# Batch 1's transposes moved from TensorE to the DMA in a gated cross-attention and LoRA block

### What does this kernel compute?

```python
# x (2, 512, 1024), ctx_4096 (2, 1024, 1024), all float32
def fake_quant(x, scale, zp):
    q = clip(round(x / scale + zp), 0, 255)
    return (q - zp) * scale

def xattn(x1, x2):                       # per batch: (512, 1024) @ (1024, 1024)
    return matmul(fake_quant(x1, s1, z1), fake_quant(x2, s2, z2))

def ffn(x):                              # 8 experts, rank 16
    q = x[:, 179:-1, :].mean(axis=1)
    routing = softmax(q @ router_W.T + router_b)
    base = x @ W.T + b
    t = einsum('bsd,erd->bser', x, A)
    return base + einsum('bser,eor,be->bso', t, B, routing) * 2.0

x = x + tanh(g_xattn) * xattn(layernorm(x), ctx_4096)
x = x + tanh(g_ffn) * ffn(layernorm(x))
```

### What does the change do?

For batch 1, ACT writes the normalised rows as one fp16 number (`high_rows`), and DVE writes the rest, float32 `xhat` less that, as a second (`low_rows`). Both are transposed by the DMA from the SP queue into SBUF, ACT copies the first into `xt_hi` and DVE the second into `xt_lo`, and the router's sums are taken of both. TensorE's transposes of tiles 4 to 7 are gone. The quantised rows of tiles 2 and 3 are transposed by the DMA too, issued by ACT. The lists of all engines are put in a new order; column sums and the attention of tile 4 now come ahead of most of tile 3's base products, and part of tile 4's base products comes among tile 7's attention. `xhat_rows` uses the four buffers of `raw`.

```diff
-        XQ_BY_DMA = (4, 5, 6, 7)
+        XQ_BY_DMA = (2, 3, 4, 5, 6, 7)
...
+
+
+            s = 2 * (t % 2)
+            return [raw[:, s + i // 2, :].bitcast(F16)[:, (i % 2) * D:(i % 2 + 1) * D] for i in range(4)]
+
+        def by_block(m):
+            return m.rearrange("p (k r) -> p k r", r=P)
 
         def ctx_8bit(c):
...
             def transpose_rows(t):
+                if t == TB:
+                    for i in XQ_BY_DMA:
+                        if i < TB:
+                            sp.wait_ge(xq_t_in[i], 16)
                 sp.wait_ge(xq_rows_ready, 2 * (t + 1))
                 sp.wait_ge(att_done[t - TB], NH)
                 sp.dma_start_transpose(xq_t[:, t % TB, :, :], xq_rows(t)).then_inc(xq_t_in[t], 16)
+
+            def transpose_high(t):
+                rows, _, turned, _ = xhat_rows(t)
+                sp.wait_ge(xh_ready, t - TB + 1)
+                if t >= TB + 2:
+                    sp.wait_ge(xt_hi_ready, NH * (t - 1))
+                    sp.wait_ge(q_high, sum(i in q_tiles for i in range(t - TB - 1)))
+                sp.dma_start_transpose(by_block(turned), rows).then_inc(xh_in[t - TB], 16)
+
+            def transpose_low(t):
+                _, rows, _, turned = xhat_rows(t)
+                sp.wait_ge(xl_ready, t - TB + 1)
+                if t >= TB + 2:
+                    sp.wait_ge(xt_lo_ready, NH * (t - 1))
+                    sp.wait_ge(q_low, sum(i in q_tiles for i in range(t - TB - 1)))
+                sp.dma_start_transpose(by_block(turned), rows).then_inc(xl_in[t - TB], 16)
...
             transpose_rows(4)
-            load_x(6)
-            store(1, 0)
             transpose_rows(5)
-            store(1, 1)
-            load_x(7)
             store(2, 0)
             transpose_rows(6)
             transpose_rows(7)
+            transpose_high(4)
+            transpose_low(4)
+            transpose_low(5)
+            transpose_high(5)
+            transpose_high(6)
             store(2, 1)
+            transpose_low(6)
             store(3, 0)
+            transpose_high(7)
+            transpose_low(7)
             store(3, 1)
             store(4, 0)
             store(4, 1)
...
+            def turn_rows(t):
+                act.wait_ge(xq_rows_ready, 2 * (t + 1))
+                act.dma_start_transpose(xq_t[:, t, :, :], xq_rows(t)).then_inc(xq_t_in[t], 16)
...
+            def high_rows(t):
+
+                act.wait_ge(ln2_bias_ready, t + 1)
+                if t >= TB + 2:
+                    act.wait_ge(xh_in[t - TB - 2], 16)
+                elif t == TB:
+                    act.wait_ge(ctx_u8_ready, 2 * K - 2)
+                else:
+                    for i in range(TB, T):
+                        wait_rows_taken(act, i)
+                nc.scalar.activation(xhat_rows(t)[0], x_sb[:, t % XS, :], ACT.Identity, bias=ln2_bias[:, t:t + 1],
+                                     scale=rstd[:, T + t:T + t + 1]).then_inc(xh_ready, 1)
+
+            def high_back(t):
+                act.wait_ge(xh_in[t - TB], 16)
+                act.wait_ge(p2_done, NH * (t - TB + 1))
+                nc.scalar.activation(xt_hi[:, t % TB, :, :], by_block(xhat_rows(t)[2]), ACT.Copy).then_inc(xt_hi_ready, NH)
...
             quantise_ctx(6)
+            centre_x(2)
             quantise_ctx(7)
-            centre_x(2)
+            turn_rows(2)
             piece_high(0)
+            correction(0, 0)
             centre_x(3)
-            correction(0, 0)
             correction(0, 1)
+            turn_rows(3)
             piece_high(1)
             piece_high(2)
...
 
             def ln2_norm(t):
                 dve.wait_ge(ln2_rstd, t + 1)
-                if t >= 1:
-                    dve.wait_ge(xt_ps, 2 * t)
+                if t > TB:
+                    dve.wait_ge(xl_ready, t - TB)
+                else:
+                    dve.wait_ge(xt_ps, NH * t)
                 nc.vector.tensor_scalar(xhat[:, :], x_sb[:, t % XS, :], mv[:, T + t, 0:1], rstd[:, T + t:T + t + 1],
                                         ALU.subtract, ALU.mult).then_inc(xhat_ready, NH)
+
+            def low_rows(t):
+
+                high, low, _, _ = xhat_rows(t)
+                dve.wait_ge(xhat_ready, NH * (t + 1))
+                dve.wait_ge(xh_ready, t - TB + 1)
+                if t >= TB + 2:
+                    dve.wait_ge(xl_in[t - TB - 2], 16)
+                nc.vector.tensor_tensor(low, xhat[:, :], high, ALU.subtract).then_inc(xl_ready, 1)
+
+            def low_back(t):
+                dve.wait_ge(xl_in[t - TB], 16)
+                dve.wait_ge(p2_done, NH * (t - TB + 1))
+                nc.vector.tensor_copy(xt_lo[:, t % TB, :, :], by_block(xhat_rows(t)[3])).then_inc(xt_lo_ready, NH)
+
+            def query_high(t):
+                i = q_tiles.index(t % TB)
+                dve.wait_ge(xh_in[t - TB], 16)
+                if i == 0:
+                    dve.wait_ge(q_ready, 1)
+                lo, hi = q_cols[t % TB]
+                nc.vector.reduce_sum(q_part[:, 2 * i, :], by_block(xhat_rows(t)[2])[:, :, lo:hi], AX_X).then_inc(q_high, 1)
+
+            def query_low(t):
+                i = q_tiles.index(t % TB)
+                dve.wait_ge(xl_in[t - TB], 16)
+                if i == 0:
+                    dve.wait_ge(q_ready, 1)
+                lo, hi = q_cols[t % TB]
+                nc.vector.reduce_sum(q_part[:, 2 * i + 1, :], by_block(xhat_rows(t)[3])[:, :, lo:hi],
+                                     AX_X).then_inc(q_low, 1)
 
             def query_part(t, h):
...
             def query(b):
-                dve.wait_ge(q_parts, parts_until(b * TB + TB - 1, NH - 1))
-                nc.vector.reduce_sum(q_sum[:, :], q_part[:, :, :].rearrange("p j k -> p k j"),
-                                     AX_X).then_inc(q_ready, 1)
+
+                if b == 0:
+                    dve.wait_ge(q_parts, parts_until(TB - 1, NH - 1))
+                    terms = q_part[:, 0:len(q_tiles), :]
+                else:
+                    dve.wait_ge(q_high, len(q_tiles))
+                    dve.wait_ge(q_low, len(q_tiles))
+                    terms = q_part[:, :, :]
+                nc.vector.reduce_sum(q_sum[:, :], terms.rearrange("p j k -> p k j"), AX_X).then_inc(q_ready, 1)
...
             ln2_stats(4, 1)
+            final(3, 0)
+            row_constant(7)
+            ln2_coef(4)
+            ln2_norm(4)
+            correct_x(6, 1)
+            correct_x(7, 0)
+            correct_x(7, 1)
+            final(3, 1)
+            low_rows(4)
             attention_out(5, 0)
-            correct_x(5, 1)
-            ln2_norm(4)
-            row_constant(6)
-            final(3, 1)
-            correct_x(6, 0)
-            correct_x(6, 1)
             ln2_stats(5, 0)
             attention_out(5, 1)
+            ln2_stats(5, 1)
             attention_out(6, 0)
-            ln2_stats(5, 1)
-            xt_low(4, 0)
-            row_constant(7)
+            low_back(4)
+            ln2_stats(6, 0)
+            ln2_coef(5)
+            attention_out(6, 1)
             ln2_norm(5)
-            xt_low(4, 1)
-            ln2_stats(6, 0)
-            attention_out(6, 1)
-            xt_low(5, 0)
-            correct_x(7, 0)
-            correct_x(7, 1)
-            query_part(5, 0)
+            low_rows(5)
             ln2_stats(6, 1)
             attention_out(7, 0)
+            ln2_coef(6)
+            ln2_norm(6)
             attention_out(7, 1)
-            ln2_norm(6)
+            low_back(5)
+            query_high(5)
+            low_rows(6)
             ln2_stats(7, 0)
-            query_part(5, 1)
-            xt_low(5, 1)
-            xt_low(6, 0)
...
             base(2, 0, halfk, K)
-            base(3, 0, 0, halfk)
             base(2, 1, 0, halfk)
             base(2, 1, halfk, K)
+            column_sums()
             lora_up(2, 0)
+            lora_up(2, 1)
+            base(3, 0, 0, halfk)
+            attend_half(4, 0, 0)
+            attend_half(4, 0, 1)
             base(3, 0, halfk, K)
-            attend_half(4, 0, 0)
-            column_sums()
-            lora_up(2, 1)
-            attend_half(4, 0, 1)
+            attend_half(4, 1, 0)
+            attend_half(4, 1, 1)
+            base(3, 1, 0, halfk)
             lora_up(3, 0)
-            base(3, 1, 0, halfk)
-            attend_half(4, 1, 0)
+            base(3, 1, halfk, K)
             attend_half(5, 0, 0)
+            lora_up(3, 1)
+            attend_half(6, 0, 0)
             attend_half(5, 0, 1)
-            attend_half(4, 1, 1)
-            base(3, 1, halfk, K)
-            attend_half(6, 0, 0)
-            lora_up(3, 1)
-            attend_half(7, 0, 0)
-            attend_half(6, 0, 1)
             attend_half(5, 1, 0)
             attend_half(5, 1, 1)
+            attend_half(6, 0, 1)
+            attend_half(6, 1, 0)
+            attend_half(7, 0, 0)
             attend_half(7, 0, 1)
-            attend_half(6, 1, 0)
-            transpose_xhat(4, 0)
-            transpose_xhat(4, 1)
```

(239 more changed lines are left out.)

79 lines of the change are left out of this document (43 added, 36 removed).

### What does the profiler show before the change?

One profiled execution on the slowest core, in us unless ns is written; L12 is line 12 of the kernel. 1 busy time (PEld: TensorE's weight loads), 2 busy tenths in 40 slices (PEclk: granted clock), 3 DMA queues, 4 the chain that ended last, 5 costly groups with the idle time before them and its releaser, 6 DMA issues.

```text
span 169.4 us, 2245 instructions
## 1 busy us (share of the span) xinstructions
PE 158.9 (94%) x770; PEld 114.5 (68%) x770; DVE 112.5 (66%) x217; ACT 67.8 (40%) x89; POOL 60.1 (35%) x51
## 2 busy tenths in 40 slices
PE   0976999999999999999999999999999999999992
PEld 0323454587887778888765645788887788888881
DVE  0898999998998555964979899988645034000412
ACT  3396999686968997069035002101121000000000
POOL 3133557999939954600040151057330000000000
PEclk9999999999999999999999999999999999999999
DMA  3999999995028120609913610000000005000331
GB/s 109 390 420 411 401 387 395 367 382 213 4 81 300 33 91 30 221 6 246 271 37 62 186 62 4 0 0 0 4 0 0 0 0 192 0 0 0 111 136 62
DMA packets 15132, 23.76 MB, mean 140 GB/s; under 512 B 6290, under 2 KB 7570, under 8 KB 15122
## 3 DMA queue, kind: packets, MB, share of 16 engines
q1 hardware_dynamic: 14978, 23.63, 40.1%
q10 hardware_dynamic: 144, 0.00, 0.0%
HBM read 18.39 MB, written 4.19 MB: 133 GB/s over the span
## 4 chain that ended last, share of the span: by engine, by line
PE 81%; DMA 5%; POOL 4%; issue 3%; ACT 2%; SPq 2%; DVE 1%; DVEq 0%; POOLq 0%
PE acc L1119 15%; PE acc L1117 15%; PE acc L1118 15%; PE acc L1076 10%; PE acc L1145 7%; DMA w_land<-ctx 5%; PE acc L1064 4%; PE tr L1112 3%; POOL w_lo L442 3%; PE t_ps L1117 3%; PE t_ps L1118 2%; PE t_ps L1119 2%; PE t_ps L1076 1%; PE misc L1076 1%; SPq L314 1%
## 5 line engine op out<-in xcount | busy, mean ns | idle before, releaser
L1117 PE MATMUL acc<-w_hi,xt_hi 128*128 128x512 f32 x96 | 38.2, 398 | 0.0
L1119 PE MATMUL acc<-w_hi,xt_lo 128*128 128x512 f32 x96 | 37.5, 390 | 0.0
L1118 PE MATMUL acc<-w_lo,xt_hi 128*128 128x512 f32 x96 | 37.3, 389 | 0.0
L817 DVE SCALAR_TENSOR_TENSOR x_sb<-acc,th,x_sb 128x512 f32<-128x512 f32 x15 | 10.8, 747 | 22.8 <-PE acc L1119 22.8
L648 DVE BATCH_NORM_STATS2 stats<-x_sb 128x6 f32<-128x512 f32 x32 | 21.7, 687 | 3.6 <-DMA x_sb<-x 3.4
L442 POOL TENSOR_TENSOR w_lo<-w_land,w_hi 128x1024 fp32r<-128x1024 f32 x8 | 21.6, 2710 | 3.6 <-ACT w_hi L523 3.6
L536 ACT ACTIVATE xt_hi<-tr 128x512 fp32r<-128x512 f32 x16 | 9.3, 595 | 32.1 <-PE tr L1112 32.0
L1119 PEld LDWEIGHTS acc<-w_hi,xt_lo 128*128 128x128 f32 x96 | 18.0, 188 | 3.9
L1117 PEld LDWEIGHTS acc<-w_hi,xt_hi 128*128 128x128 f32 x96 | 18.0, 188 | 3.6
L1118 PEld LDWEIGHTS acc<-w_lo,xt_hi 128*128 128x128 f32 x96 | 18.0, 188 | 3.6
L450 POOL TENSOR_TENSOR x_sb<-x_sb,gbias 128x1024 f32<-128x1024 f32 x8 | 19.1, 2391 | 3.2 <-DVE xhat L757 3.2
(11 more groups left out here) (101 smaller groups left out, 244.1 us busy)
## 6 DMA issues: line engine op xcount, KB each, us to landing
w_land<-ctx SPq DMA_DIRECT2D x8, 512.0 KB, 8.7
w_land<-w_t SPq DMA_DIRECT2D x8, 512.0 KB, 9.4
raw<-ctx SPq DMA_DIRECT2D x8, 512.0 KB, 5.3
out<-x_sb SPq DMA_DIRECT2D x15, 256.0 KB, 2.3
x_sb<-x SPq DMA_DIRECT2D x7, 512.0 KB, 8.7
x_sb<-x SPq DMA_DIRECT2D x2, 256.0 KB, 3.7
b_land<-b_t SPq DMA_DIRECT2D x2, 256.0 KB, 10.0
a_land<-a_t SPq DMA_DIRECT2D x2, 256.0 KB, 10.9
```

The source lines that it names most:

```text
L1117: nc.tensor.matmul(dst, lhs_hi, rhs_hi, start=first, stop=False)
L1118: nc.tensor.matmul(dst, lhs_hi, rhs_lo, start=False, stop=False)
L1119: return nc.tensor.matmul(dst, lhs_lo, rhs_hi, start=False, stop=last)
```

### How fast was the old version?

| | before |
|---|---|
| median of 3 runs | 172.29 us (171.39 to 173.25) |
| the profiled execution | 171.47 us, span 169.4 us |
| PE busy | 158.9 us (94%), 770 matmuls |
| DVE busy | 112.5 us (66%) |
| ACT busy | 67.8 us (40%) |
| POOL busy | 60.1 us (35%) |
| DMA | 23.76 MB, mean 140 GB/s |
| one `xhat` pass of DVE, 128x1024 | 0.81 us, the four start at 97.9 to 120.8 us |
| DMA busy share, 10 to 40 us | 1.0 in each ten us |
| granted TensorE clock | 1.00 throughout (2.4 GHz) |

### Did it help?

Run time went up by 9.0%.

| | before | after |
|---|---|---|
| median | 172.0 us (171.39 to 173.25) | 188.22 us (186.6 to 189.89) |
| ratio to before | | 1.0902 (95% interval 1.0797 to 1.1007) |
| span of the profiled execution | 169.4 us | 185.7 us |
| PE busy, matmuls | 158.9 us, 770 | 160.0 us, 722 |
| DVE busy | 112.5 us | 126.9 us |

The kernel became 9% slower. Executions counted as slow are left out of the ratio and of the times of the experiments: one of the changed kernel's four (without it the median is 188.0 us), two of the four with the bias additions moved, one of the four with the loads held, and one of the eight of the kernel before that ran beside the last two experiments. (In the excerpt of the diff, the lines from `s = 2 * (t % 2)` on are the body of `xhat_rows(t)`.) TensorE executes 48 fewer instructions and is still busy 1.1 us longer, because some ran at a lower clock.

What follows compares the result with a forecast made beforehand. TensorE was taken to bound the kernel: 172.3 us less 4.4 us of removed transposes plus 0.9 us of allowed losses (0.3 waiting, 0.6 in front) gave 168.8 us, range 165.8 to 172.8 us.

Steps and rivals of the forecast that it cites:

- The step that failed: In front, ACT's two transposes meet a DMA full until 40 us; 0.6 us lost was allowed.
- its worst case: Late transposes make tiles 2 and 3 wait 2 us each, and `lora_down(1)` waits 4 us for tile 7: 175.9 us.
- The issue: In front, issuing the two transposes takes 2.5 us from ACT, which feeds POOL's `w_lo` pieces in the chain.
- The second step that failed: Batch 1: tile 7's low part back at about 124 us, TensorE asking at 125 us; 0.3 us of waiting allowed.
- 5 us of lead: The new order starts batch 1's column sums and tile 4's attention about 5 us earlier.
- The term for `xhat`: Batch 1: eight half transposes of `xhat`, 0.44 us each, leave TensorE's list, 3.5 us gained.
- The count of VectorE's list: Batch 1: last normalised tile at 117 to 119 us, its low part back at about 124 us.
- The other removed work: Quantised rows of tiles 2 and 3, two groups of eight blocks of 0.45 us, leave TensorE: 0.9 us.

Runs made afterwards that it cites:

- the last two experiments: Changed kernel with rows on TensorE, bias additions moved, two low parts held: 173.13 us; kernel before with tiles 2 and 3's rows by DMA: 185.06 us.

### Why was the prediction wrong?

Forecast were 168.8 us and a gain; measured were 188.2 us, 9% slower.

**The main cause: two DMA transposes landed late.** The quantised rows of tiles 2 and 3 were issued from ACT's queue at 21.1 and 25.5 us, while the 16 DMA engines were full of weights and context (busy share 1.05 to 1.18), and landed after 11.2 and 15.5 us. TensorE, which had spent 0.45 us on each of these transposes, waited 5.7 and 3.1 us for them, and ran the first 16 matmuls of tile 2 in 5.6 us instead of the 3.6 that they take with the rows transposed by TensorE, at a granted clock of 0.57 after idling. With this part alone put into the kernel before, in its old order, the kernel took 185.06 us against 172.14: 12.9 us of the 16. In the changed kernel with the bulk loads held back until they had landed, the same transposes landed in 3.4 and 4.0 us, so it is the company and not the queue or the transpose. The profile counts 2256 packets on ACT's queue, 144 of which are the scalars that the kernel before loads there too: 2112 for the two transposes, or, if they are spread evenly, 66 on each engine for one. As an estimate, spread over the whole 11.2 to 15.5 us that is one packet per 0.17 to 0.23 us, against 0.05 to 0.06 us with the loads held.

The Trainium skill, in "DMA: Bandwidth & Descriptors", section "Queues, rings and completion order", says that each DMA engine takes turns between the queues it has work for, a packet at a time. That the landings took 11.2 and 15.5 us beside loads and 3.4 and 4.0 us without fits this; the turns themselves are not seen in a trace.

The prediction had this mechanism: it said that the two transposes meet a DMA that is full until 40 us. The step that failed is its price. It put 0.6 us into the sum, and 4 us into its worst case, where the kernel before showed a landing of 3.1 us only for transposes issued between 74.8 and 92.2 us, when the DMA had room, and a busy share of 1.0 from 10 to 40 us. A landing measured in a stretch where the DMA had room was carried into a full one. The issue was priced too low as well: the prediction counted 2.5 us of ACT's time for the two, and they took 1.31 and 3.01 us, though that is not on the chain that ended last.

**The second step that failed: VectorE's pass times beside GpSimd.** The prediction counted VectorE's list for batch 1 at pass times measured elsewhere, had tile 7's low part back at about 124 us, just in time, and allowed 0.3 us of waiting. It did not look at what GpSimd would do meanwhile. The new list puts all four bias additions of batch 1 (11.3 us) behind the last reciprocal root; beside them three of VectorE's passes took 2.75, 2.88 and 3.41 us instead of 0.80, 0.69 and 1.22. `lora_down(1)` waited 3.7 us, and its first half ran at 0.43 us a matmul instead of 0.23. With only the bias additions moved behind the router's sum, the three passes took 0.81, 0.69 and 1.23 us, the wait was gone, and the kernel took 181.6 us, 6.4 us less (two executions, 180.64 and 182.63 us). That the DMA round trips alone would make tile 7 late was not confirmed: in the changed kernel batch 1's transposes of `xhat` landed in 3.0 to 3.2 us, and with the bias moved TensorE had no wait there. The prediction's worst case does hold a wait of 4 us of `lora_down(1)`, close to the 3.7 measured, but for another reason (VectorE gaining no lead), so that agreement is luck.

The Trainium skill, in "SBUF — State Buffer", section "SBUF: two separate sides", says that VectorE and GpSimd share one pair of ports as an exclusive lock: whoever starts first keeps it for the whole instruction and the other is blocked. It says this of a GpSimd instruction (for a VectorE operation with two SBUF inputs, one that reads SBUF) on one side and a VectorE operation with two SBUF inputs or in a 2-port mode on the other. The traces agree. In the kernel with the rows back on TensorE and the bias additions moved, two GpSimd passes started first (21.91 and 27.73 us), and VectorE's passes, started at 22.06 and 27.95 us, ended 0.55 us after GpSimd's did; alone they take 0.81 and 0.74 us. In the changed kernel VectorE's quantising of tile 3 started first (23.35 us) and took its 0.81 us, and the GpSimd pass begun at 23.55 us took 2.83 us instead of 2.35. Passes such as the statistics kept their 0.69 us beside GpSimd.

**The third: the order in front is not free.** With tiles 2 and 3 transposed by TensorE again and all else as changed, the kernel took 180.95 us, 7.1 us less and not the 12.9 of the part alone, and `lora_up(0)` still began 6.4 us later than before (71.3 against 64.9). In the changed kernel this loss hides under the wait for the DMA. Part of it is again VectorE behind GpSimd: with the bias additions moved as well (175.6 us), quantising tile 3 took 2.74 us instead of 0.81 and tile 0's first correction 2.69 instead of 0.74 beside the first two low parts of the weights. Holding those two low parts back too brought 175.6 to 173.1 us. The other 4.8 us up to `lora_up(0)` belong to the new order, loads or lists. 3.2 us of them are there at the first `xhat`: VectorE had tile 0's statistics together at 31.58 us instead of 28.36. Which entries of the lists cost them stays open. So even with these three repairs the kernel is no faster than before (173.13 against 172.14 us). The prediction took the new order as a gain of 5 us of lead and no price.

**What was right.** The term for `xhat`: eight half transposes of 0.44 us leave TensorE, 3.5 us. With the bias additions moved out of the way, TensorE's time from `lora_up(0)` to the end fell from 101.2 to 98.3 us, so 2.9 of the 3.5 us are gained there, the new order of batch 1 included; no run has the transposes by the DMA in the old order. The count of VectorE's list was right too, once GpSimd was out of its way: with the bias additions moved, the last tile was normalised at 132.1 us and its low part was back at 138.0. `lora_up(0)` began 13.9 us later than before in that kernel; with this taken off, the two come at about 118 and 124 us, and the forecast was 117 to 119 and about 124. The other removed work, 0.9 us for the quantised rows, was right as a size (two transposes of 0.45 us) and cost 12.9 us in return.

In the profiled executions TensorE ended 16.4 us later (182.4 against 166.1). Of these, 12.7 us arise up to `lora_up(0)`, which is 6.3 us that vanish with the transposes back on TensorE and 6.4 us that remain; and 3.6 us arise from there on, which is a gain of 2.9 us and a loss of 6.6 us by the bias additions. The two parts in front overlap: the late landing alone, in the old order, put `lora_up(0)` 13.5 us later, more than all of the 12.7.

### What carries over to other kernels?

A DMA's time to landing belongs to the stretch in which it was measured: before moving work of half a microsecond to the DMA, look at the busy share at the moment it would be issued, and where loads fill it, expect it to take several times as long (here 9 to 16 us instead of 3 to 4). Add up a list of VectorE only after laying GpSimd's list beside it; large GpSimd passes belong where VectorE works on nothing that another engine waits for. Taking a small item off the list of the engine that bounds the kernel gains only its own length (here 0.9 us), and loses whatever its result then comes later.

### What did the runs show of the hardware?

- The same two SBUF transposes from the same queue landed in 3.4 and 4.0 us with the bulk loads held. Beside the loads they landed in 11.2 and 15.5 us (the changed kernel), 8.6 and 14.0 us (with the bias additions moved), and 12.6 and 14.6 us (the old order).
- They cost the loads too, from 25 us on: between 25 and 29 us the changed kernel moved 278 GB/s, and 395 with these two transposes back on TensorE. Between 21 and 25 us it moved 304 GB/s, but without them 297, so this dip against the 387 of the kernel before belongs to the new order of the loads; the router's weights were in flight then, issued at 12.6 us instead of 49.9. That they are the cause is not shown.
- VectorE beside GpSimd: a conversion from fp16 grew from 0.69 to 2.88 us, a float32 `xhat` pass from 0.80 to 2.75 us; the statistics (bn_stats) stayed at 0.69 us.
- After idling for 3.7 us TensorE ran at 0.43 us a matmul instead of 0.23 for the 12 matmuls that followed, so the wait cost some 2.6 us more. After idling for 2.8 us there was a dip in one kernel (quantised rows by TensorE and bias additions moved: a granted clock of 0.62 between 36 and 40 us) and none in another (only the rows by TensorE: 1.00 in the same window).
